# Plain token order for y's 16-bit planes, and another order of the statistics, modulation and count steps

## The diff under test

Columns of y's planes stand for tokens in natural order, where before a plane's column c*128+p held token p*4+c. So partition p of the tokens' tile holds tokens p, 128+p, 256+p and 384+p, and y's moments are written to memory in pieces of 4 bytes (before: 16 bytes). The other edits are of order. POOL takes x's inverse deviation ahead of the add of the counts, and waits for the scaled h before that add. ACT modulates m ahead of x. DVE takes x's statistics before the two late low chunks, and does m_low before h_low. SP waits for the scaled h before x's rows are loaded.

```diff
--- before.py
+++ after.py
@@ -294,10 +294,10 @@
             return ap[:, k * T:(k + 1) * T]
 
         def plane(j):
-            return planes[:, :, j, :].rearrange("q h (c p) -> q h c p", c=C)
+            return planes[:, :, j, :]
 
         def y_bits(j):
-            return y[:, :, :].bitcast(U16).rearrange("q h (p c j) -> q j h c p", c=C, j=2)[:, j, :, :, :]
+            return y[:, :, :].bitcast(U16).rearrange("q h (t j) -> q j h t", j=2)[:, j, :, :]
 
         y_planes = nc.dram_tensor("y_planes", [2 * D, T], U16, kind="Internal").ap()
         m_planes = nc.dram_tensor("m_planes", [2 * T, D], U16, kind="Internal").ap()
@@ -331,11 +331,14 @@
 
             def statistics_out(k, t):
                 wait(sp, rstd_ready[k], t + 1)
-                sp.dma_start(stat_rows[k].rearrange("j (p c) -> p j c", c=C), moments[k][:, :, :])\
+                by_partition = stat_rows[k].rearrange("j (p c) -> p j c" if k == "x" else "j (c p) -> p j c", c=C)
+                sp.dma_start(by_partition, moments[k][:, :, :], allow_slow_non_contiguous=k == "y")\
                     .then_inc(rows_out[k], 16)
 
             def statistics_in(k, t):
                 wait(sp, rows_out[k], (t + 1 - FIRST[k]) * 16)
+                if k == "x":
+                    wait(sp, normed["x"], H * (t - FIRST["x"]))
                 sp.dma_start(rows[k][:, :, :], stat_rows[k].partition_broadcast(P)).then_inc(rows_in[k], 16)
 
             def planes_to_memory(t):
@@ -556,12 +559,14 @@
                     inverse_std("y", s + A)
                 if ends(s):
                     low(s, EARLY)
+                if live(s, S):
+                    inverse_std("x", s + S)
+                if live(s, X):
+                    wait(pool, normed["x"], H * (s + X - FIRST["x"] + 1))
                 if live(s, E) and s < NT:
                     add_count(s, p)
                 if s == NT:
                     last_blocks(p)
-                if live(s, S):
-                    inverse_std("x", s + S)
 
             def weight_low(hi_count, raw, hi, lo):
                 pool.wait_ge(w_hi_ready, hi_count)
@@ -771,10 +776,13 @@
                 if live(s, 0):
                     for k in range(6, F):
                         hidden(s, k)
+                if live(s, B) and not goes_back("m", s):
+                    modulate_m(s, p)
+                    m_high(s, p)
                 if live(s, X):
                     modulate_x(s, p)
                     h_high(s)
-                if live(s, B):
+                if live(s, B) and goes_back("m", s):
                     modulate_m(s, p)
                     m_high(s, p)
                 if s % 2 == 0 and live(s, A):
@@ -1092,6 +1100,10 @@
                     stats_of("y", s, p)
                     stats_settled("y", s)
                     moments_of("y")
+                if live(s, S):
+                    stats_of("x", s, p)
+                    stats_settled("x", s)
+                    moments_of("x")
                 if live(s, 0) and not ends(s):
                     chunk_low(s, F - 2)
                 if live(s, X):
@@ -1102,21 +1114,16 @@
                 if live(s, X):
                     scale("x", s, 0)
                     scale("x", s, 1)
-                if live(s, S):
-                    stats_of("x", s, p)
-                if live(s, S):
-                    stats_settled("x", s)
-                    moments_of("x")
-                if live(s, X):
-                    h_low(s)
-                if live(s, A) and goes_back("y", s):
-                    normalise_by_token("y", s, p)
                 if s % 2 == 0 and live(s, A):
                     wo_times_gain(s // 2 + 1)
                 if live(s, B):
                     m_low(s, p)
+                if live(s, X):
+                    h_low(s)
                 if s % 2 == 0 and live(s, A):
                     wo_low(s // 2 + 1)
+                if live(s, A) and goes_back("y", s):
+                    normalise_by_token("y", s, p)
                 if live(s, A) and not goes_back("y", s):
                     normalise("y", s, p)
 
```

## The program it belongs to

```python
h = _layernorm(x) * (1 + ca) + sa
q, v = x @ Wq.T, x @ Wv.T                  # _attn_ref, of h; 16 heads
state = _decay_scan(v, decay)              # along the tokens
y = _layernorm(q * state, ln_gamma, ln_beta)
x = x + ga * ((y * silu(h @ Wg.T)) @ Wo.T)
h = _layernorm(x) * (1 + cb) + sb
u = square(relu(h @ W_fc.T)) @ W_proj.T    # 256 -> 1024 -> 256
# five spiking steps on u; their mean count is scaled by gb and added to x
x = x + gb * count(u)
```

## The kernel as it stood

| | |
|---|---|
| time, median of 3 | 621.73 us (621.38 to 623.94) |
| profiled execution, its span | 622.36 us, 620.5 us |
| PE, DVE, ACT, POOL busy | 94%, 86%, 66%, 51% |
| transfer queue q1 | 104,320 packets, 82.98 MB |
| copy of y to planes (1,024 elements), ACT and POOL | 2,071 and 2,054 ns, 13 each |
| copy of m to halves (1,024 elements), ACT and POOL | 1,058 and 1,036 ns, 14 each |
| y's rows back from memory, issue to landing | 4.4 us |
| waits: ACT h for DVE h; PE fc_ps for ACT m_hi | 55.8 us in 13; 15.6 us in 12 |

### Profiler output for the unedited kernel

The page is one execution under the profiler, slowest core; times in us unless marked ns, Lnnn a source line. Parts: engine busy times, 40 slices in busy tenths (PEclk is TensorE's granted clock), DMA queues, the critical chain, the costliest instruction groups (busy, mean ns, idle before and its releaser), DMA issues.

```text
span 620.5 us, 9183 instructions
## 1 busy us (share of the span) xinstructions
PE 582.7 (94%) x3409; PEld 501.2 (81%) x3409; DVE 531.1 (86%) x869; ACT 412.4 (66%) x585; POOL 317.4 (51%) x262
## 2 busy tenths in 40 slices
PE   8987999999998999999899999989999898999996
PEld 7775888878787897878888787888878788888876
DVE  4588599899998999989898999989999897977567
ACT  4354968666785866768586686858678586676560
POOL 2555734737265463726546372564636355262445
PEclk7999999999999999999999999999999999999999
DMA  8522454646544475463646566455563537030102
GB/s 347 164 76 102 127 132 166 156 135 170 178 129 116 163 173 160 118 192 119 155 166 148 159 147 162 134 137 170 137 204 110 163 103 203 1 85 19 43 1 69
DMA packets 104653, 84.37 MB, mean 136 GB/s; under 512 B 66192, under 2 KB 91808, under 8 KB 104352
## 3 DMA queue, kind: packets, MB, share of 16 engines
q1 hardware_dynamic: 104320, 82.98, 46.8%
q10 hardware_dynamic: 288, 0.79, 0.3%
HBM read 46.94 MB, written 22.67 MB: 112 GB/s over the span
## 4 chain that ended last, share of the span: by engine, by line
DVE 51%; ACT 20%; PE 11%; issue 10%; POOL 5%; DMA 2%; DVEq 0%; ACTq 0%; SPq 0%; POOLq 0%
DVE h L889 6%; DVE spikes L931 5%; DVE state L939 5%; DVE z_lo L983 4%; ACT h L712 3%; ACT m L693 3%; DVE m_tok L918 3%; DVE stats_m L862 3%; DVE m_lo L973 3%; PE fc_ps L1197 3%; DVE h L882 3%; DVE spikes L928 3%; DVE y L967 3%; DVE x L959 3%; ACT h_hi L722 3%
## 5 line engine op out<-in xcount | busy, mean ns | idle before, releaser
L495 POOL TENSOR_TENSOR sq_lo<-hidden_f,sq_hi 128x512 fp32r<-128x512 f32 x97 | 130.9, 1364 | 148.2 <-ACT sq_hi L663 146.3
L1244 PE MATMUL drive<-proj_hi,sq_hi 128*128 128x256 f32 x480 | 136.9, 285 | 7.2 <-DVE sq_lo L1012 7.1
L1244 PE MATMUL drive<-proj_lo,sq_hi 128*128 128x256 f32 x480 | 134.8, 281 | 0.0
L1244 PE MATMUL drive<-proj_hi,sq_lo 128*128 128x256 f32 x480 | 134.7, 281 | 0.0
L1197 PE MATMUL fc_ps<-m_hi,fc_hi 128*128 128x512 f32 x256 | 103.1, 403 | 16.5 <-ACT m_hi L700 15.6
L1197 PE MATMUL fc_ps<-m_hi,fc_lo 128*128 128x512 f32 x256 | 101.1, 395 | 0.0
L1244 PEld LDWEIGHTS drive<-proj_hi,sq_hi 128*128 128x128 f32 x480 | 90.4, 188 | 11.2 <-DVE sq_lo L1012 10.0
L649 ACT ACTIVATE hidden_f<-fc_ps 128x512 f32<-128x512 f32 x128 | 74.8, 585 | 24.4 <-PE fc_ps L1197 24.2
L1244 PEld LDWEIGHTS drive<-proj_lo,sq_hi 128*128 128x128 f32 x480 | 90.4, 188 | 0.6
L1244 PEld LDWEIGHTS drive<-proj_hi,sq_lo 128*128 128x128 f32 x480 | 90.5, 188 | 0.0
L663 ACT ACTIVATE sq_hi<-hidden_f 128x512 fp32r<-128x512 f32 x128 | 80.7, 630 | 4.0 <-DVE hidden_f L1007 0.5
(11 more groups left out here) (146 smaller groups left out, 1222.1 us busy)
## 6 DMA issues: line engine op xcount, KB each, us to landing
xt<-x_tok SPq DMA_DIRECT2D x16, 512.0 KB, 6.0
xr<-x_tok SPq DMA_DIRECT2D x16, 512.0 KB, 7.6
out_tok<-x SPq DMA_DIRECT2D x15, 512.0 KB, 5.3
h<-x_ch SPq DMA_DIRECT2D x14, 512.0 KB, 6.8
rows_x<-stat_rows_x SPq DMA_DIRECT2D x14, 512.0 KB, 4.7
m_planes<-by_token SPq DMA_DIRECT2D x14, 512.0 KB, 3.2
y_planes<-by_token SPq DMA_DIRECT2D x13, 512.0 KB, 2.8
rows_y<-stat_rows_y SPq DMA_DIRECT2D x13, 512.0 KB, 4.4
```

Source lines behind the costliest of these rows:

```text
L495: nc.gpsimd.tensor_tensor(sq_lo[:, k, :], sq[:, k % SQ, :], sq_hi[:, k, :].bitcast(F32), ALU.subtract).then_inc(sq_lo_ready, 1)
L1244: last = nc.tensor.matmul(out[:, c * D:(c + 1) * D], x[:, c * P:(c + 1) * P], w, start=start and i == 0, stop=stop and i == len(weights) - 1)
```

## Forecast, written ahead of the run

The prediction took tensor and vector engines, neither saturated, to hold each other up at handovers. Three gains less the costs of x's statistics and the scatter made 1.1 us off some 13 full tiles, 14 us: 608 us, range 598 to 620.

## Timing with the edit

Change in run time: +13.7%.

The changed kernel takes 707.4 us (median of 4 runs, 705.54 to 711.28) and the kernel before, in 4 runs beside it, 621.96 us (621.38 to 623.94). The ratio is 1.1374, with a 95% interval of 1.1347 to 1.14. The profiled span is 705.4 us.

The account below looks back on a forecast made before the run.

Parts of the forecast that it names:

- What bounds the kernel: In one 36.20 us tile, tensor and vector engines hold each other up at handovers; at most about 2 us winnable.
- the 1.1 us of the forecast: Predicted gain off each of some 13 full tiles, 14 us in all.
- The scatter: Write of y's moments, 1,024 pieces of 4 bytes for 256 of 16: about 2 us more than 2.8 us.
- The slack: Y's rows land near 341.6 us, used at 344.96: 3.3 us shrink to about 1, or nothing if tiles end 1.5 sooner.
- The strongest way to be slower: Scatter takes 5 us more instead of 2, vector engine waits for y's rows every tile: 635 us; slower 0.11.
- The add of the counts behind h's scaling: GpSimd's add waits until the vector engine has scaled h (3.48 us): frees up to 2.2 us, part of which returns.
- m ahead of x, and the tensor engine's wait for m_hi: M modulated in ScalarE's idle time before h: m_lo's 1.27 us wait ends, tensor engine's 15.6 us wait mostly goes.
- The faster copies of y: Both copies of y to planes fall from 2.07 and 2.05 us to 1.06 and 1.04; 0.70 us token wait shrinks.
- x's statistics ahead of the late low chunks: 1.8 us of statistics delay both late low chunks the projection needs, using up the 0.70 us and about as much again.
- Nothing at either end: All gain comes from some 13 full tiles; nothing is gained or lost at either end of the kernel.
- the forecast of 608 us: Predicted time of the whole changed kernel, range 598 to 620 us; chance of faster 0.80.

## Looking back

### Why the prediction was wrong

- **What bounds the kernel.** The prediction said that the tensor and vector engines hold each other up at handovers, and that about 2 us of a tile could be won. With the new orders alone (y's old token order and the old write of its moments put back) a full tile got 0.95 us shorter, and with all of the change but the scatter 1.0 us (36.5 to 35.5), so some of that room was there. That this is near the 1.1 us of the forecast is partly luck: the vector engine's wait for m_hi grew, and the faster copies of y brought nothing that shows. In the changed kernel neither engine bounds a tile: 15.4 us of 42 in the chain are the write of y's moments and the read of its rows.
- **The scatter, the step that failed.** The prediction took 45 ns a packet from the queue's mean busy share, and so "about 2 us more than today's 2.8 us". It measured 7.5 us more: y's moments land after 10.3 us. The packets' busy time was no measure of it: the packets of the queue kept a transfer engine busy for 290.4 us before, as a mean of the 16 (46.8% of 620.5 us), and for 297.0 us after (42.1% of 705.4 us). That is about 0.5 us a write, while each write took 7.5 us longer. The delay shows as waits of up to 7.5 us of the vector engine for y's rows, 78.4 us in 12 tiles. **This one transfer is the cause of the whole loss:** the changed kernel takes 707.4 us, and with y's moments written by 16 bytes again and all else kept (their reordering is then left out) it takes 619.1 us. The kernel before with only the plane order and the scatter takes 690.0 us. The new orders of work make it slower by 17 us when the scatter is there, and faster by 2.9 us without the new token order and its scatter.
- **The slack.** The prediction said that y's rows land 3.3 us ahead of their use. That goes by one read in the kernel before, with a landing of 4.4 us: `337.18 0.34 SPq L339 DMA_DIRECT2D rows_y<-stat_rows_y  x1`. It was one of the tiles with the most slack. In the 12 full tiles the read was issued 5.4 to 7.8 us ahead of its first use, 6.9 on average, which leaves about 2.5 us. In the changed kernel with the write alone put back it is 5.8 us on average and the landing 4.1, which leaves 1.7. So of 7.5 us more some 5.8 show in a tile, and the read lands 0.4 us later besides. A full tile takes 6.9 us more with the scatter than without it (42.4 and 35.5 us); what makes up the rest was not measured by itself.
- **The strongest way to be slower.** The prediction named a scatter that takes 5 us more, waits for y's rows in every tile, and 635 us. It was the right mechanism with too small a size. The prediction gave slower only 0.11, because it took the bytes and the packets' busy time for the price.
- **The add of the counts behind h's scaling.** This was right, by the full 2.2 us: the scaling fell from 3.48 to 1.28 us, and the add slows nothing else there, because (2.41 us at 331.19 with the orders alone) it now falls where the vector engine waits for m_hi. But most of these 2.2 us were then spent in that wait.
- **m ahead of x, and the tensor engine's wait for m_hi.** The tensor engine's wait, 15.6 us, went with the orders alone. But the prediction held that m_lo would stop waiting for m_hi, and with the orders alone it waited longer, 45.4 us against 20.4 in all (47.5 with the faster copies too). ScalarE's idle time before h was not free for m: m's transfer lands 2.80 us after ScalarE is ready for it, and h, ready by then, waits behind m.
- **The faster copies of y.** The prediction had them fall from 2.07 and 2.05 us to those of m, 1.06 and 1.04 us. The sizes were right (1.06 and 1.04 us, read in the changed kernel at 361.6 us). Their gain was not: without the scatter the kernel takes 619.1 us with them and 618.9 us without. So the forecast of 608 us would have been 11 us too low even with no scatter in it.
- **x's statistics ahead of the late low chunks.** The tensor engine's wait for those chunks went from 7.1 to 10.2 us over 14 tiles with the orders alone: the cost is about 0.2 us a tile. The prediction's own numbers, 1.8 us of statistics less a wait of 0.70, make 1.1 us and not "about as much again".
- **Nothing at either end.** This failed too. In the round behind the 12 full tiles y goes back to channels through the tensor engine, and the changed order of the vector engine holds that behind m_low, which waits for m_hi: with the orders alone this round takes 40.1 us instead of 32.9. It eats 7.1 of the 11.4 us which the new orders gain elsewhere. Ahead of the first full tile the changed kernel loses 7.2 us; with the write alone put back it loses 2.4 there (first pass at 94.30 us instead of 91.91), so about 4.8 us go to the first scatter, by one trace each.

The Trainium skill, "DMA: Bandwidth & Descriptors", section "Specifications", says that below 512 bytes a transfer does a read-modify-write. No run here shows the read-modify-write itself; the runs do show that size alone is not the price, as 1,024 pieces of 4 bytes land in 3.1 us when they stand 64 bytes apart. The same page of the Trainium skill, section "Rules for kernel authors", says that an access whose last dimension is strided becomes one descriptor per element, and advises to make it contiguous. The trace agrees: 768 more packets a tile.

### What to carry to other kernels

Don't price a transfer of many tiny pieces by the queue's mean time per packet or by its bytes: if it stands between a computation and its use, its landing time counts, and small pieces side by side in memory can land several times later than the same pieces apart (here 10.3 us against 3.1). Where a new layout saves 1 us on two engines off the chain and adds a scatter on it, compare the slack in front of the transfer's use with its landing, over many tiles and not in one, and measure the scatter alone first. Before moving an operation ahead on an engine with a fixed order, look at what it waits for, in the rounds at the ends too, since all behind it waits along.

### What the runs showed of the hardware

Two measures of the writes of y's moments, both a mean over 13 tiles: SP's wait for them, and the time from the issue of the first write to that of the read of the rows, which waits for all writes. The second counts two writes fully.

| what is written | pieces of 4 bytes | SP's wait, us a tile | first write to read, us | time, us |
|---|---|---|---|---|
| 16-byte pieces only (no scatter) | 0 | 2.4 | 2.9 | 619.1 |
| 4-byte pieces 64 bytes apart, then 16-byte pieces | 1,024 | 3.3 | 4.4 | 625.8 |
| 4-byte pieces 8 bytes apart, then 16-byte pieces | 1,024 | 6.2 | 7.7 | 670.8 |
| 4-byte pieces 4 bytes apart, then 16-byte pieces | 512 | 8.0 | 9.1 | 690.9 |
| 4-byte pieces 4 bytes apart (the change) | 1,024 | 9.8 | 10.3 | 707.4 |

All but the last leave out the reordering of y's statistics, in whole or in part. With 1,024 small pieces the delay grows as they move closer. With the distance kept at 4 bytes, half as many, with a second write behind them, take 1.2 us less (one run): the number counts too, but halving it takes away far less than half. The runs don't separate the distance from the size of the area that is written (4, 8 and 64 KB for 1,024 pieces at 4, 8 and 64 bytes), nor from the part that the writers play: at 8 bytes each 64 bytes belong to one partition, at 4 bytes to sixteen. What in the memory or the transfer engines makes the pieces wait stays open.

The tensor engine's granted clock fell along with this, to a mean of 0.927 (before 0.994) and 0.88 in the tile from 350.5 to 392.7 us, between the full 2.4 GHz and the lower level of 1.2. Ahead of it the engine had stood still at the start of the tiles, 41.9 us in 13 waits for ScalarE, itself held up by y. How much the clock adds to the loss was not measured by itself. The tensor engine's busy time for the same 3,409 products rose from 582.7 to 614.8 us, so as an estimate it adds no more than some 32 of the 85 us. With the scatter gone the mean is 0.984.
